# Phase one in a new order, the first input and weight pieces of phase two made in its closing, and the bias sum as two rounded products

## What was changed

1. In `phase_a` the instruction lists of ScalarE and VectorE get another order in the opening, the period and the closing; TensorE's list is the same but for its closing (7 and 5 joint steps around the transposes in place of 8 and 4). Several buffers of phase one now lie over buffers of phase two.
2. The last tile's closing also loads tile 0 of `h2`, mixes and splits it, and loads the first three weight pieces; `phase_bc` finds them there.
3. The wait for the last stores of `rc` goes from the end of phase one to the load queue of phase two.
4. The bias sum: `b2` is added to the accumulator, the sum is split in a rounded high half and a low half, and TensorE takes two products in the rounded type in place of two in float32.

```diff
@@ phase_a, load queue, closing
+                        next_input(q, b)
...
+                h2_ready.item(sp, q, b, M)
+                piece(0, stages["x0"][:])
+                x1_ready.item(sp, q, b, 1)
+                piece(1, stages["rc"][:])
+                wkv_ready.item(sp, q, b, 2)
+                piece(2, stages["x1"][:])
@@ phase_a, TensorE, closing
-                joint_part(q, b, 0, 8)
+                joint_part(q, b, 0, 7)
                 wkv_ready.item(pe, q, b, 2)
                 transposes(v, ot_ready, behind_products(q, b))
-                joint_part(q, b, 8, 4)
+                joint_part(q, b, 7, 5)
@@ phase_a, ScalarE
+            def next_front():
+                act.wait_ge(next_in.sem, 16)
+                nc.scalar.copy(h[:, 0, :, 0], next_h_last[:, 0]).then_inc(next_halo.sem, 1)
+                act.wait_ge(next_halo.sem, 1)
+                for hf in range(2):
+                    for m in range(hf * HB, (hf + 1) * HB):
+                        ins = nc.scalar.mul(mixf[:, NEXT_PAIR, m], h[:, 0, m, 0:N], rest[:, NEXT_REST, m:m + 1])
+                    ins.then_inc(next_pre.sem, 1)
+                nc.scalar.copy(next_h_last[:, 0], h[:, 0, :, N])
+            def next_high(q, b, hf):
+                act.wait_ge(next_full.sem, hf + 1)
+                ot_ready.item(act, q, b, T)
+                mine = slice(hf * HB, (hf + 1) * HB)
+                nc.scalar.copy(in_hi[:, mine], mixf[:, NEXT_PAIR, mine]).then_inc(next_hi.sem, 1)
@@ phase_a, ScalarE, period (part)
+                wt_high(q, b, 5, 1)
+                high(q, nxt, "k", 0, lambda hf: used["rc"].place(act, q, b, hf + 1))
                 pre(q, nxt, "v", 0, lambda hf: used["rc"].place(act, q, b, hf + 1))
-                high(q, nxt, "k", 0, lambda hf: used["rc"].place(act, q, b, hf + 1))
-                wt_high(q, b, 5, 1)
...
-                wt_high(q, b, 17, 2)
+                share_of_first(q, nxt, 0)
                 joint_out(q, b)
-                wt_high(q, b, 19, 1)
+                wt_high(q, b, 16, 4)
                 rc_out(q, b)
@@ phase_a, ScalarE, closing (part)
+                wt_high(q, b, 7, 6)
                 early_high(1)
-                wt_high(q, b, 10, 4)
+                early_high(2)
+                wt_high(q, b, 13, 1)
+                next_front()
                 h2_stored.place(act, q, b, 1)
                 to_h(q, b, h2_ready, h2_taken, 1, "ln2_g", "ln2_b")
...
-                early_high(2)
+                next_high(q, b, 0)
+                next_high(q, b, 1)
                 rc_out(q, b)
 
             periods(act, period, closing)
 
-            for s in rc_stored:
-                act.wait_ge(s.sem, 16 * (1 + B * Q * T // 2))
@@ phase_a, VectorE, closing (part)
                 low(q, b, "rc", 1)
+                next_mix(0)
+                next_mix(1)
                 early_low(2)
+                next_low(0)
+                next_low(1)
@@ phase_bc, load queue
-            sp.dma_start(h2[:, :, 1:], scratch["h2"][0]).then_inc(h2_in.sem, 16)
+            sp.sem_inc(h2_in.sem, 16)
             sp.dma_start(cols[:], io["cols"]).then_inc(cols_in.sem, 16)
-            for i in range(len(PIECES)):
+            for s in rc_stored:
+                sp.wait_ge(s.sem, 16 * (1 + B * Q * T // 2))
+            for i in range(STAGED, len(PIECES)):
                 piece(i)
@@ phase_bc, TensorE, step 14
-                            acc_step.item(pe, q, b, O)
-                            b_in[b].item(pe, q, 0, 2)
+                            acc_lo_ready.item(pe, q, b, 1)
                             bias_out.place(pe, q, b, 1)
-                            nc.tensor.matmul(bias_sum[:], ones[:], acc[:], start=True, stop=False)
-                            nc.tensor.matmul(bias_sum[:], ones[0:1, :], b2[:, b], start=False, stop=True
+                            nc.tensor.matmul(bias_sum[:], ones[:], acc_hi[:], start=True, stop=False)
+                            nc.tensor.matmul(bias_sum[:], ones[:], acc_lo[:], start=False, stop=True
                                              ).then_inc(bias_summed.sem, 1)
@@ phase_bc, ScalarE
-            halo(0, 0)
-            pre(0, 0, 0)
-            pre(0, 0, 1)
-            split_input(0, 0)
+            for s in (halo_step, pre_ready, in_hi_ready):
+                act.sem_inc(s.sem, 2)
             piece_high(0)
...
+                    if o == 13:
+                        acc_full.item(act, q, b, 1)
+                        bias_stored.place(act, q, b, 1)
+                        nc.scalar.copy(acc_hi[:], acc[:]).then_inc(acc_hi_ready.sem, 1)
@@ phase_bc, GpSimd
+            def bias_halves(q, b):
+                acc_step.item(pool, q, b, O)
+                b_in[b].item(pool, q, 0, 2)
+                nc.gpsimd.tensor_tensor(acc[0:1, :], acc[0:1, :], b2[:, b], ALU.add).then_inc(acc_full.sem, 1)
+                acc_hi_ready.item(pool, q, b, 1)
+                acc_full.item(pool, q, b, 1)
+                nc.gpsimd.tensor_tensor(acc_lo[:], acc[:], acc_hi[:].bitcast(F32), ALU.subtract
+                                        ).then_inc(acc_lo_ready.sem, 1)
```

More of the change, by code:

```diff
@@ L97, with piece_source, phase_a, over @@
 EARLY = 3
+PIECES = (("v", 0), ("v", 1), ("v", 2), ("k", 3), ("v", 3))
+STAGED = 3
+def piece_source(io, i):
+    kind, j = PIECES[i]
+    if kind == "k":
+        return io["wkc"][:, j * C:(j + 1) * C].rearrange("(m p) n -> p m n", p=P)
+    return io["wvc"][j * M * P:(j + 1) * M * P].rearrange("(m p) n -> p m n", p=P)
 A_STEPS = 12
-def phase_a(nc, io, scratch, w_hi, w_lo):
+def phase_a(nc, io, scratch, w, at, next_h_last, inputs, stages, rc_stored, piece_in):
     semaphores = []
+    (w_hi, w_lo), (in_hi, in_lo) = w, inputs
     with ExitStack() as ctx:
+        def over(name, place, shape, dt=F32):
+            return nc.alloc_sbuf_tensor_at("a_" + name, shape, dt, offset=at[place])
         def sb(name, shape, dt=F32):
@@ L125, in phase_a @@
         WK, WV, WR, WRC = range(4)
+        ee = over("ee", "x1", [P, 2, HB, N])
+        xn = over("xn", "x0", [P, T, C])
+        going = over("going", "w2", [P, 2, C])
+        gate = over("gate", "rc", [P, T, C])
+        mixf = over("mixf", "sq_hi", [P, 2, M, N])
+        mix_lo = over("mixf_lo", "sq_hi", [P, 2, M, N], F32R)
+        v = over("v", "in_hi", [P, M, N])
+        mix_hi = sb("mix_hi", [P, 2, HB, N], F32R)
+        SLOTS = 4
+        wt_lo, wt = in_place("wt", [P, SLOTS, 2, C])
+        wt_hi = sb("wt_hi", [P, SLOTS, 2, C], F32R)
+        k = sb("k", [P, B, M, N])
+        x = sb("x", [P, B, T, C])
+        h = sb("h", [P, 2, M, N + 1])
+        mx = sb("mx", [P, HB, N + 1])
+        sm = sb("sm", [P, HB, N + 1])
+        dl = sb("dl", [P, HB, N])
+        aa = sb("aa", [P, HB, N + 1])
         cols = sb("cols", [P, len(COLS) * M])
-        rest = sb("rest", [P, 4, M])
+        rest = sb("rest", [P, 5, M])
         ident = sb("ident", [P, P])
         half_neg = sb("half_neg", [P, T])
[L131 to L138, removed]
         stats = sb("stats", [P, 2, T, 6])
@@ L159, in phase_a, with col @@
         a_last = sb("a_last", [P, B, M])
[L161 to L165, removed]
+        def col(name, m):
+            i = COLS.index(name) * M + m
+            return cols[:, i:i + 1]
         ring = [ctx.enter_context(nc.psum_tensor(f"a_ring{i}", [P, 512], F32)) for i in range(4)]
@@ L191, in phase_a @@
         wc_stored = [sig(f"wc_stored{m}", 1, places=1, unit=16) for m in range(M)]
-        rc_stored = [sig(f"rc_stored{s}", T // 2, places=1, unit=16) for s in range(2)]
         ln_step = [sig(f"ln_step{w}", 2) for w in range(2)]
@@ L229, in phase_a @@
         rc_taken = sig("rc_taken", T, places=T)
+        next_in = sig("next_in")
+        next_halo = sig("next_halo")
+        next_pre = sig("next_pre")
+        next_full = sig("next_full")
+        next_hi = sig("next_hi")
+        next_lo = sig("next_lo")
         early_in = [sig(f"early_in{i}") for i in range(EARLY)]
@@ L256, in early, with next_input, piece @@
                              ).then_inc(early_in[i].sem, 16)
+            def next_input(q, b):
+                full_ready["r"].item(sp, q, b, 2)
+                halo_step[0].item(sp, q, b, 2)
+                h2_stored.item(sp, 0, 0, 1)
+                sp.dma_start(h[:, 0, :, 1:], scratch["h2"][0]).then_inc(next_in.sem, 16)
+            def piece(i, to):
+                sp.dma_start(to, piece_source(io, i)).then_inc(piece_in[i].sem, 16)
             def weights(q, b, o):
@@ L770, in early_low, with next_mix, next_low @@
                                         ).then_inc(early_lo.sem, 1)
+            def next_mix(hf):
+                dve.wait_ge(next_pre.sem, hf + 1)
+                for m in range(hf * HB, (hf + 1) * HB):
+                    ins = nc.vector.scalar_tensor_tensor(mixf[:, NEXT_PAIR, m], h[:, 0, m, 1:], col("cmix_k", m),
+                                                         mixf[:, NEXT_PAIR, m], ALU.mult, ALU.add)
```

(100 more changed lines are left out.)

134 lines of the change are left out of this document (51 added, 83 removed).

## What the kernel has to compute

```python
h = layer_norm(x, ln1_g, ln1_b)
k = time_shift(h, mix_k) @ Wk_t.T
v = time_shift(h, mix_v) @ Wv_t.T
r = jax.nn.sigmoid(time_shift(h, mix_r) @ Wr_t.T)
x = x + r * wkv(w, time_first, k, v)          # a scan over the tokens
h2 = layer_norm(x, ln2_g, ln2_b)
kc = time_shift(h2, cmix_k) @ Wk_c.T           # 512 -> 2048
rc = jax.nn.sigmoid(time_shift(h2, cmix_r) @ Wr_c.T)
x = x + rc * (jnp.square(jax.nn.relu(kc)) @ Wv_c.T)
...
x = _layernorm(x + cross_attention(x, ctx))    # 16 heads, 77 keys
h1 = jnp.einsum('gmh,goh->gmo', xg, W1) + b1   # 8 groups, no function between
y  = jnp.einsum('gmo,gho->gmh', h1, W2) + b2
x = _layernorm(x + y)
```

## The kernel as it stood

| what | us |
|---|---|
| median of three runs (lowest to highest) | 2073.49 (2073.12 to 2075.27) |
| the profiled execution, its own time | 2075.59 |
| its span | 2073.8 |
| TensorE busy | 1963.3 (95%) |
| VectorE busy | 1504.1 (73%) |
| ScalarE busy | 1168.7 (56%) |
| GpSimd busy | 163.8 (8%) |
| TensorE busy in 104 to 206 us (a period of phase one) | 98.99 of 102.00 |
| TensorE busy in 0 to 104 us | 75.98 of 104.00 |
| TensorE busy in 716 to 820 us (closing of phase one) | 92.63 of 104.00 |
| VectorE busy in 104 to 206 us and in 716 to 820 us | 92.97 and 76.11 |
| phase one, idle of TensorE until a low half of a mix | 9.3 in 8 waits |

### Profiler output for the unedited kernel

One profiled execution on the slowest core, in us unless ns is written; L12 is line 12 of the kernel. 1 busy time (PEld: TensorE's weight loads), 2 busy tenths in 40 slices (PEclk: granted clock), 3 DMA queues, 4 the chain that ended last, 5 costly groups with the idle time before them and its releaser, 6 DMA issues.

```text
span 2073.8 us, 25289 instructions
## 1 busy us (share of the span) xinstructions
PE 1963.3 (95%) x9072; PEld 1605.2 (77%) x9072; DVE 1504.1 (73%) x2323; ACT 1168.7 (56%) x2560; POOL 163.8 (8%) x91
## 2 busy tenths in 40 slices
PE   5999999999999996999999999999998899999988
PEld 4778787877877875788888888888777777887876
DVE  7889898989898985555455455554546777877787
ACT  7768776777778674422222232222246777767772
POOL 0000000000000000000101001010100311100131
PEclk9999999999999998999999999999999999999999
DMA  4143434342525355515142240513440111110121
GB/s 164 54 159 126 165 128 160 104 175 100 193 95 179 122 185 206 185 45 183 52 132 95 89 165 19 182 68 116 158 134 23 67 67 67 67 42 25 67 67 46
DMA packets 116098, 231.99 MB, mean 112 GB/s; under 512 B 12379, under 2 KB 13147, under 8 KB 112901
## 3 DMA queue, kind: packets, MB, share of 16 engines
q1 hardware_dynamic: 101365, 196.80, 27.9%
q10 hardware_dynamic: 14608, 33.58, 4.2%
HBM read 179.68 MB, written 50.66 MB: 111 GB/s over the span
## 4 chain that ended last, share of the span: by engine, by line
PE 50%; issue 5%; ACT 3%; DVE 2%; POOL 0%; DMA 0%; POOLq 0%; SPq 0%; DVEq 0%; ACTq 0%
PE b_wide L87 7%; PE b_wide L88 7%; PE b_wide L89 7%; PE b_pair L89 6%; PE b_pair L88 6%; PE b_pair L87 6%; ACT c_pr L1749 2%; PE b_spare L87 2%; PE b_spare L89 2%; PE b_spare L88 2%; PE b_bias_sum L88 1%; PE b_bias_sum L89 1%; PE b_bias_sum L87 1%; PE b_wide L1470 1%; ACT c_ot_hi L1775 0%
## 5 line engine op out<-in xcount | busy, mean ns | idle before, releaser
L1875 ACT ACTIVATE b_relu<-b_wide 128x512 f32<-128x512 f32 x128 | 76.6, 598 | 504.4 <-PE b_wide L89 504.4
L2299 DVE TENSOR_TENSOR b_sq<-b_relu 128x512 f32<-128x512 f32 x128 | 88.5, 691 | 238.1 <-ACT b_relu L1875 237.9
L87 PE MATMUL a_joint<-a_wt_hi 128*128 128x512 f32 x512 | 205.2, 401 | 21.0 <-DVE a_wt_lo L757 21.0
L87 PE MATMUL b_wide<-b_in_hi,w_hi 128*128 128x512 f32 x512 | 202.5, 395 | 17.0 <-POOL b_in_lo L2044 17.0
L88 PE MATMUL a_joint<-a_wt_lo,a_wt_hi 128*128 128x512 f32 x512 | 200.9, 392 | 0.0
L89 PE MATMUL a_joint<-a_wt_hi,a_wt_lo 128*128 128x512 f32 x512 | 200.6, 392 | 0.0
L88 PE MATMUL b_wide<-b_in_lo,w_hi 128*128 128x512 f32 x512 | 200.2, 391 | 0.0
L89 PE MATMUL b_wide<-b_in_hi,w_lo 128*128 128x512 f32 x512 | 200.2, 391 | 0.0
L87 PE MATMUL b_pair<-b_wv_hi,b_sq_hi 128*128 128x512 f32 x512 | 199.3, 389 | 0.0
L89 PE MATMUL b_pair<-b_wv_hi,b_sq_lo 128*128 128x512 f32 x512 | 199.2, 389 | 0.0
L88 PE MATMUL b_pair<-b_wv_lo,b_sq_hi 128*128 128x512 f32 x512 | 199.2, 389 | 0.0
(11 more groups left out here) (315 smaller groups left out, 4789.1 us busy)
## 6 DMA issues: line engine op xcount, KB each, us to landing
a_wt<-w_dram SPq DMA_DIRECT2D x128, 512.0 KB, 3.6
b_w<-w_dram SPq DMA_DIRECT2D x128, 256.0 KB, 2.9
a_x<-x_dram SPq DMA_DIRECT2D x8, 1024.0 KB, 5.6
h_scratch<-a_h ACTq DMA_DIRECT2D x8, 1024.0 KB, 4.5
x_scratch<-a_x ACTq DMA_DIRECT2D x8, 1024.0 KB, 6.4
wc_scratch<-a_k ACTq DMA_DIRECT2D x32, 256.0 KB, 2.0
rc_scratch<-a_going ACTq DMA_DIRECT2D x32, 256.0 KB, 2.0
b_h<-h_scratch SPq DMA_DIRECT2D x8, 1024.0 KB, 5.7
```

Of the source, the lines that this page charges most:

```text
L87: nc.tensor.matmul(out, s_hi, m_hi, start=start, stop=False)
L1875: nc.scalar.activation(relu[:, o % 2], wide[o % 2][:], ACT.Relu).then_inc(relu_done.sem, 1)
L2299: nc.vector.tensor_tensor(sq[:, o % 2], relu[:, o % 2], relu[:, o % 2], ALU.mult).then_inc(sq_done.sem, 1)
```

## A guess before measuring

TensorE was taken to bound the kernel, busy for 95% of the span. 2073.5 - 14 (boundary) - 2.5 (clock) - 12 (bias sum) - 4 (order of phase one) = 2041 us, with 2028 to 2053 holding it 8 times in 10.

## Timing with the edit

The edit saved 2.2% of the run time.

| what | before | after |
|---|---|---|
| median in the same session, us (4 runs each; lowest to highest) | 2074.38 (2073.12 to 2076.25) | 2028.75 (2028.07 to 2029.98) |
| span of the profiled execution, us | 2073.8 | 2026.8 |

The ratio is 0.9781 (95% interval 0.9769 to 0.9793): the kernel is 45.6 us faster. The predicted time was 2041 us with a range of 2028 to 2053.

The account below looks back on a forecast made before the run.

Parts of the forecast that it names:

- The boundary: Between TensorE's last product of phase one and the first wide product: 17.00 us idle falls to 3, a gain of 14.
- The clock after the pause: The 13 products from 832.52 us, 0.44 us apart, run at 0.23 if the short pause doesn't lower the clock: 2.5 us.
- The bias sum: TensorE's 2.0 us become two products in the rounded type of 0.23 each: 1.5 us saved 8 times, so 12.
- The order of phase one: TensorE's waits for low halves of weights (21.0 us) and mixes (9.3) go only in part, as VectorE is busy: 4 us.
- The new places of the buffers alone: Follow-up rival, phase one's period: buffer places removed the waits; old order stays within 4 us of 2029. No chance given.
- VectorE's order alone: Follow-up theory, period's tail: VectorE's old order makes joint step 15 wait, 7 us in all, about 2036. No chance given.

Follow-up runs that it names:

- run 8: Not a label: the words read "in the profiled run", then "8 of the distances". The run is the profiled execution of the kernel after, span 2026.8 us.

## Afterwards

### Why the prediction was right in its direction, and where it missed

The time was predicted as 2041 us, 32.5 below before, and came out at 2028.75, 45.6 below. Three places carry the outcome. TensorE stands still less in phase one: the new order of the period is worth 15.9 us (with the old period put back alone the kernel took 2044.65 us). It stands still less at the boundary: the input prepared early is worth 10.9 (2039.66 us with that taken back alone). And it does less slow work in the bias sum, worth 13.0 (2041.72 us with the float32 products put back alone). Some 4 us of the opening of phase one and 1.4 us of the moved wait for the stores come on top, both read from traces. The range given was 2028 to 2053, and the result lies 0.75 us above its lower end. That it still held is luck: the largest term of the outcome had been put at a fifth of its size.

**The boundary, forecast as 14 us less of pause: right.** The distance from the last product of phase one to the first wide product fell from 17.39 to 3.91 us, 13.5 less. With the input again loaded, mixed and split in phase two, and all else as in the kernel after, it was 17.15 us: without the prepared input, the early weight pieces don't shorten it. With the wait for the last stores back at the end of phase one it was 5.35. The work moved into the closing of phase one was not quite free, though VectorE had room there: net, 10.9 us of the time hang on it.

**The clock after the pause, forecast as 2.5 us back: mis-sized.** The condition was that the short pause doesn't lower the clock. It did: in the profiled run 8 of the distances that follow are 0.41 to 0.43 us again, and 1.0 us came back.

**The bias sum, forecast as 12 us: right.** Two float32 products took 2.00 us, two in the rounded type 0.45, and the sum in two halves was always ready. The Trainium skill, in "FP8 and Floating Point Precision", section "TensorE Precision Notes", says that true float32 makes 4 passes through the array. The trace agrees: 0.95 and 1.05 us for one float32 product against 0.23, and the product with a single row on the contracted side costs no less than the full one.

**The order of phase one, forecast as 4 us: this is the step that failed.** It measured 20.6 us between the starts of the last products of phase one (815.13 and 794.55), of which 16.4 are the period and some 4 the opening; the closing gave nothing net. The prediction had the right count of what was there: in each period TensorE waited 1.1 us ahead of joint step 11 and 0.8 ahead of joint step 15 for low halves of the weights, and 1.4 for one of a mix. It then wrote most of it off, since VectorE is busy for 93 of 102 us in a period. The waits for the mixes did stay, but the other two went whole, and a period went from 96.8 to 94.1 us. VectorE's busy share is no bound, for three reasons that the runs show:

1. The waits were not for lack of VectorE's time but for the place of operations in its list. With the mix of r and the running sum moved ahead of one low half again, same work on each engine, the kernel took 2037.34 us, and the wait before joint step 11 was back in six periods.
2. VectorE's idle time was itself made by the order. Its work in a period is the same, 87.8 us of busy time, in 96.8 us before and in 94.1 after. From 100 to 705 us it waited 49.0 us for ScalarE in the kernel before and 34.8 in the kernel after. How this time divides says little by itself: with the tail of the old order put back on VectorE alone, it waited 19.5 us for ScalarE's first products of the mixes (21.5 before, 3.5 after), and the kernel took 2030.01 us, hardly slower. With the tail put back on both engines it took 2037.10 us, and joint step 15 waited again. So the second wait went away by ScalarE's order: its product for the mix of rc comes sooner, and its exponentials, which wait 1.89 us for VectorE in that last kernel, no longer stand ahead of a high half that VectorE needs. These two were moved together, and their shares are not known.
3. The idle time in the table of waits is less than what a wait costs. Before step 15, in the kernel with the old period, the row says 0.76 us. Its distance to the product ahead is 1.14 us where 0.23 is normal, and the next is 0.33: 1.0 us in all. Sixteen waits fewer is some 4 us (an estimate from this one) that no table of idle time shows.

The rivals that came up on the way fell. The new places of the buffers alone are not it: they were the new ones in every experiment, and the old period brought 96.8 us back. VectorE's order alone is not what removed the second wait.

The Trainium skill, in "Perfetto Trace Analysis", section "Optimization Strategy", says that a gap which repeats on the engine that should be busy can mean that there is too little SBUF or PSUM, in buffer count or tile size. Here such a gap repeated in each period, and it went away with the same four weight slots and the same four PSUM banks for each use; it came back with nothing but the order put back.

Of the 4 us of the opening, 2.5 are a shorter wait: ScalarE copies v out of PSUM ahead of its exponentials, and TensorE waits 3.2 us for it in place of 5.7. Most of the rest goes with the clock, low for 7 distances behind the first product and 7 behind that copy, in place of 13 and 12; against that the first product came 1.0 us later. No experiment put the opening back alone, so this is read from the two traces.

### What to carry to other kernels

A wait of one microsecond that comes back in every period is not to be written off because the engine that it waits for is 90% busy: look at what stands just ahead of the late operation in that engine's list, and whether its deadline is later. Where a value goes back and forth between two engines, look at both lists: VectorE's old order alone cost next to nothing here, and with ScalarE's old order beside it 7.1 us more. Look above all for an operation that itself waits and stands ahead of one that the other engine needs. At a barrier between phases, price the whole chain from first load to first product (12.9 us here), and make it in the slack ahead of the barrier.

### What the runs showed of the hardware that was not expected

- The clock after a short pause differs from trace to trace, with the same code behind the pause. The same pause at the boundary (3.5 us of idle time) was followed by 8 slow distances of 0.41 to 0.43 us in the kernel after, by 14 in the kernel with VectorE's old tail, and by none in the kernel with the running sum moved ahead of step 11. The Trainium skill, in "TensorE: Matmul & The Clock Gate", Part 1, says of the start of a kernel that the number of matmuls at the low clock varies between runs of one kernel, and advises against fitting a model to a count. The traces agree for a pause in the middle.
- A GpSimd sum of one row of 512 (1x512) took 1.66 us by the profile, and a GpSimd subtraction of 128x512 took 1.36. Fewer partitions bought nothing. Spans on GpSimd are rough, but the wait for the sum bears it out: ScalarE's copy of the result starts 1.86 us after the start of the first one (862.20 and 864.06 us).
